# Relative attention with the value and output weights multiplied per head on the chip, and the heads added in PSUM

## The diff under test

In the preamble, before the tables are needed, PE turns the value weights of each head (8 transposes of 128x128), DVE copies them to a new buffer `v_turned` (128x1024), PE multiplies them with the output weights of the same head (8 matmuls, placed after the fourth head of `rel_k`), and DVE copies the products over the value weights in `a2_w`. From there on "v" of a head is x (Wv_h Wo_h). In the main block `share` leaves PE and ACT's `values` leaves ACT: PE multiplies the probabilities directly with that v, the tokens of the query as rows, in 4 matmuls of 128 columns in place of 2 of 256, and all 8 heads of a batch accumulate in the same two PSUM banks. DVE reads them once per batch, in `result`.

```diff
@@ preamble, tensor engine
+            pe.wait_ge(m.loaded["a2"], m.total["a2"])
+            pe.wait_ge(xT_moved, 2)
+            for h in range(H):
+                last = nc.tensor.transpose(m.psum[:, h // 4, h % 4 * P:(h % 4 + 1) * P], m.a2_w[:, 2, h * P:(h + 1) * P], m.ident[:, :])
+            last.then_inc(vT_ready, 1)
             pe.wait_ge(loaded, 32)
             for h in range(H):
+                if h == 4:
+                    pe.wait_ge(vT_moved, 1)
+                    pe.wait_ge(xT_moved, 4)
+                    for k in range(H):
+                        last = nc.tensor.matmul(m.psum[:, 2 + k // 4, k % 4 * P:(k % 4 + 1) * P], v_turned[:, k * P:(k + 1) * P], m.a2_out[:, k, :],
+                                                start=True, stop=True)
+                    last.then_inc(fold_ready, 1)
@@ preamble, vector engine
+            dve.wait_ge(vT_ready, 1)
+            nc.vector.tensor_copy(v_turned[:, :], m.psum[:, 0:2, :].rearrange("p b f -> p (b f)")).then_inc(vT_moved, 1)
+            dve.wait_ge(fold_ready, 1)
+            nc.vector.tensor_copy(m.a2_w[:, 2, :], m.psum[:, 2:4, :].rearrange("p b f -> p (b f)"))
@@ main block
-        ps_o = m.psum[:, 6, 0:SEQ]
-        ps_y = m.psum[:, 7, 0:PAIR * D]
+        ps_y = m.psum[:, 6:8, 0:D]
@@ main block, tensor engine
             def values(u, n, h):
                 pe.wait_ge(pT_ready, H * n + h + 1)
-                pe.wait_ge(o_moved, H * n + h + 1)
-                for kt in range(2):
-                    last = nc.tensor.matmul(ps_o, v[:, h, kt, :], pT[:, kt, :], start=(kt == 0), stop=(kt == 1))
-                last.then_inc(oT_ready, 1)
-
-            def share(u, n, h):
-                pe.wait_ge(o_moved, H * n + h + 2)
-                pe.wait_ge(y_used, H * n + h + 1)
-                for t in range(PAIR):
-                    last = nc.tensor.matmul(ps_y[:, t * D:(t + 1) * D], oT[:, h % 2, t * P:(t + 1) * P], m.a2_out[:, h, :], start=True, stop=True)
+                if h == 0:
+                    pe.wait_ge(y_used, n + 1)
+                for t in range(PAIR):
+                    for kt in range(2):
+                        last = nc.tensor.matmul(ps_y[:, t, :], pT[:, kt, t * P:(t + 1) * P], v[:, h, kt, :],
+                                                start=(h == 0 and kt == 0), stop=(h == H - 1 and kt == 1))
                 last.then_inc(y_ready, 1)
-            run(pe, [(0, scores), (3, positions), (-1, transposes), (4, projections), (-1, values), (-2, share)])
+            run(pe, [(0, scores), (3, positions), (-1, transposes), (4, projections), (-1, values)])
@@ main block, scalar engine
-            def values(u, n, h):
-                act.wait_ge(oT_ready, H * n + h + 1)
-                nc.scalar.activation(oT[:, h % 2, :], ps_o, ACT.Copy).then_inc(o_moved, 1)
-            run(act, [(0, exponentials), (3, positions), (4, projections), (-1, values)])
+            run(act, [(0, exponentials), (3, positions), (4, projections)])
@@ main block, vector engine
-            def share(u, n, h):
-                nc.vector.drain()
-                dve.wait_ge(y_ready, H * n + h + 1)
-                before = m.a2_b_out[:, :] if h == 0 else acc[:, :]
-                nc.vector.tensor_tensor(acc[:, :], ps_y, before, ALU.add).then_inc(y_used, 1)
+            def result(u, n, h):
                 if h == H - 1:
+                    nc.vector.drain()
+                    dve.wait_ge(y_ready, H * n + H)
+                    nc.vector.tensor_tensor(acc[:, :].rearrange("p (t f) -> p t f", t=PAIR), ps_y,
+                                            m.a2_b_out[:, :].rearrange("p (t f) -> p t f", t=PAIR), ALU.add).then_inc(y_used, 1)
                     nc.vector.drain()
                     residual_begin(nc, m, xn, n, acc[:, :], 1.0)
```

More of the change, by code:

```diff
@@ L1900, in relative_attention @@
         w_rel, positions = sb("w_rel", [96, 2, 1024]), sb("positions", [96, 2, 512])
+        v_turned = sb("v_turned", [P, H * P])
         loaded, tr_ready, rel_ready, rel_moved = (sem(k) for k in ("loaded", "tr_ready", "rel_ready", "rel_moved"))
+        xT_moved, vT_ready, vT_moved, fold_ready = (sem(k) for k in ("xT_moved", "vT_ready", "vT_moved", "fold_ready"))
         block = ctx.enter_context(nc.Block())
@@ L1935, in _ @@
                 dve.wait_ge(tr_ready, q + 1)
-                nc.vector.tensor_copy(m.XT[:, q * 512:(q + 1) * 512], m.psum[:, q, :])
+                nc.vector.tensor_copy(m.XT[:, q * 512:(q + 1) * 512], m.psum[:, q, :]).then_inc(xT_moved, 1)
+            dve.wait_ge(vT_ready, 1)
+            nc.vector.tensor_copy(v_turned[:, :], m.psum[:, 0:2, :].rearrange("p b f -> p (b f)")).then_inc(vT_moved, 1)
+            dve.wait_ge(fold_ready, 1)
+            nc.vector.tensor_copy(m.a2_w[:, 2, :], m.psum[:, 2:4, :].rearrange("p b f -> p (b f)"))
     with ExitStack() as ctx:
@@ L1948, in relative_attention @@
         pT = sb("pT", [P, PAIR, SEQ])
-        oT = sb("oT", [P, 2, SEQ])
         acc = sb("acc", [P, PAIR * D])
@@ L1953, in relative_attention @@
         names = ("xs_ready", "qk_ready", "q_ready", "v_ready", "v_moved", "pos_ready", "pos_moved", "s_ready", "s_used",
-                 "nmax_ready", "e_ready", "p_ready", "tr_ready", "pT_ready", "oT_ready", "o_moved", "y_ready", "y_used")
+                 "nmax_ready", "e_ready", "p_ready", "tr_ready", "pT_ready", "y_ready", "y_used")
         (xs_ready, qk_ready, q_ready, v_ready, v_moved, pos_ready, pos_moved, s_ready, s_used,
-         nmax_ready, e_ready, p_ready, tr_ready, pT_ready, oT_ready, o_moved, y_ready, y_used) = (sem(k) for k in names)
+         nmax_ready, e_ready, p_ready, tr_ready, pT_ready, y_ready, y_used) = (sem(k) for k in names)
         pos_written = [sem(f"pos_written{j}") for j in range(2)]
@@ L2109, in _ @@
             dve.sem_inc(s_used, 1)
-            dve.sem_inc(o_moved, 1)
             dve.sem_inc(y_used, 1)
@@ L2113, in _ @@
                 dve.sem_inc(pos_written[j], 16)
-            run(dve, [(0, maxima), (-1, transposes), (0, division), (4, projections), (-3, end), (-2, share)])
+            run(dve, [(0, maxima), (-1, transposes), (0, division), (4, projections), (-3, end), (-2, result)])
         @block.gpsimd
```

## The computation

```
Q = (q @ w_qs).reshape(B, L, H, Dk).transpose(0, 2, 1, 3) * scale
K = (q @ w_ks).reshape(B, L, H, Dk).transpose(0, 2, 1, 3)
V = (q @ w_vs).reshape(B, L, H, Dv).transpose(0, 2, 1, 3)
attn = einsum('bnqd,bnkd->bnqk', Q + rel_embed_bias, K)
attn_pos = relative_shift(einsum('bnqd,nkd->bnqk', Q + rel_pos_bias, rel_k))
a = softmax(attn + attn_pos, axis=-1)
out = einsum('bnqk,bnkd->bnqd', a, V)
return out.transpose(0, 2, 1, 3).reshape(B, L, H * Dv) @ w_out + b_out
```

## Baseline

| | us |
|---|---|
| median of 3 executions | 2553.79 |
| lowest and highest of them | 2549.93, 2562.5 |
| the profiled execution | 2568.21 |
| its span | 2566.4 |
| preamble, from its first PE instruction to the first projection | 1481.04 to 1506.34 |
| main block, to the last DVE instruction of its norm | 1506.34 to 1861.70 |

### Its profile

How to read it: one execution, slowest core, us unless ns; L and a number is a source line. 1 busy time by engine, 2 the same in 40 slices (tenths; PEclk the granted TensorE clock), 3 DMA queues, 4 the chain that set the end, 5 groups by cost and what they waited for, 6 DMA issues and landing times. The chain is left out here.

```text
span 2566.4 us, 40401 instructions
## 1 busy us (share of the span) xinstructions
PE 2127.1 (83%) x13860; PEld 1681.5 (66%) x13860; DVE 1467.1 (57%) x3930; ACT 1001.0 (39%) x2247; POOL 131.4 (5%) x191
## 2 busy tenths in 40 slices
PE   3578788669995884899799989999889987688876
PEld 1455455459992222899799958888689984455543
DVE  6644354655667998566522237777632228555537
ACT  1245344332222330222344445555444435234334
POOL 1100000110001001000000000000000000000000
PEclk9778677769997996899799989999989989566658
DMA  5000000000000000000000024433300000000000
GB/s 155 7 1 1 1 1 1 29 1 1 0 0 1 0 1 0 34 0 0 1 1 0 0 83 128 123 123 123 97 1 0 0 1 0 1 1 0 0 1 16
DMA packets 47126, 59.75 MB, mean 23 GB/s; under 512 B 7089, under 2 KB 44689, under 8 KB 46323
## 3 DMA queue, kind: packets, MB, share of 16 engines
q1 hardware_dynamic: 47023, 58.43, 7.4%
HBM read 32.20 MB, written 26.21 MB: 23 GB/s over the span
## 5 line engine op out<-in xcount | busy, mean ns | idle before, releaser
L701 ACT ACTIVATE m2a_hid<-psum,m_b 128x256 f32<-128x256 f32 x256 | 100.2, 474 | 114.7 <-PE psum L55 114.6
L701 ACT ACTIVATE m2b_hid<-psum,m_b 128x256 f32<-128x256 f32 x256 | 100.3, 474 | 113.9 <-PE psum L55 113.9
L686 PE MATMUL psum<-m_w,m2a_hid 128*128 128x128 f32 x1024 | 126.2, 278 | 0.0
L686 PE MATMUL psum<-m_w,m2b_hid 128*128 128x128 f32 x1024 | 125.8, 277 | 0.0
L719 DVE SCALAR_TENSOR_TENSOR m2b_acc<-psum,m2b_gates,m2b_acc 128x128 f32<-128x128 f32 x128 | 39.0, 346 | 147.9 <-PE psum L686 147.9
L719 DVE SCALAR_TENSOR_TENSOR m2a_acc<-psum,m2a_gates,m2a_acc 128x128 f32<-128x128 f32 x128 | 39.0, 346 | 147.3 <-PE psum L686 147.3
L686 PEld LDWEIGHTS psum<-m_w,m2a_hid 128*128 128x128 f32 x1024 | 122.2, 194 | 0.6
L686 PEld LDWEIGHTS psum<-m_w,m2b_hid 128*128 128x128 f32 x1024 | 121.8, 194 | 0.6
L2050 ACT ACTIVATE a_p<-a_p,a_nmax 128x256 f32<-128x256 f32 x128 | 64.0, 500 | 141.7 <-DVE a_nmax L2077 141.7
L1793 DVE TENSOR_REDUCE a_nmax<-psum 128x2 f32<-128x512 f32 x128 | 82.9, 687 | 48.7 <-PE psum L1634 48.6
L1056 DVE TENSOR_TENSOR_SCAN a1s_clamped<-a1s_clamp_coef,a1s_bounds 128x1024 f32<-128x1024 f32 x48 | 108.6, 2265 | 0.0
(11 more groups left out here) (608 smaller groups left out, 5687.6 us busy)
## 6 DMA issues: line engine op xcount, KB each, us to landing
a_scratch<-a_pos SPq DMA_DIRECT2D x64, 384.0 KB, 2.7
a_shifted<-a_scratch SPq DMA_DIRECT2D x64, 256.0 KB, 3.1
m_w<-in_m_w SPq DMA_DIRECT2D x1, 2048.0 KB
arena<-in_m_w SPq DMA_DIRECT2D x1, 2048.0 KB, 8.8
arena<-in_m_up SPq DMA_DIRECT2D x1, 1760.0 KB, 7.6
a_w<-in_a_w SPq DMA_DIRECT2D x1, 1536.0 KB, 7.5
out<-X SPq DMA_DIRECT2D x1, 1024.0 KB, 5.1
m_down<-in_m_down SPq DMA_DIRECT2D x1, 880.0 KB
```

The source lines that it names most:

```text
L686: last = nc.tensor.matmul(ps_y(e % 2)[:, t * D:(t + 1) * D], hid[:, e % 2, c * SEQ + t * P:c * SEQ + (t + 1) * P], m.m2_w2[:, e, c, :], st ...
L701: last = nc.scalar.activation(hid[:, e % 2, c * SEQ:(c + 1) * SEQ], ps_up(e % 2)[:, c * SEQ:(c + 1) * SEQ], ACT.Gelu, bias=m.m2_b1[:, e * ...
```

## On the chip

Run time went down by 0.73%.

The changed kernel takes 2538.61 us, the median of 16 executions (2530.29 to 2554.64); the kernel before, run beside it, takes 2554.66, the median of 16 (2549.93 to 2570.23). The ratio is 0.9927 with a 95% interval of 0.9908 to 0.9945: 0.73% faster, or some 18.6 us, between 14 and 23.5 (the two medians as they stand lie 16.05 us apart). The forecast was 20.3 us less and 2533.5 us. The profiled execution took 2538.53 us, with a span of 2536.7.

The account below looks back on a forecast made before the run. PE's own queue was taken to bound the kernel. The terms -26.8 (`share`), 0, +6.4 (batch ends), -1.7 (tail) and +1.8 (preamble) sum to -20.3 us, a median of 2533.5 us, range 2522 to 2548.

Parts of the forecast that it names:

- three signs of being wrong: Slots 4.9 us or more with `positions` waiting for kk; 8 `values` passes over 1.0; batch ends costing over 2 each.
- PE sets the pace, and `share` comes off it: Main block: PE's queue sets the pace; `share`, 0.44 us a slot, leaves it in 61 slots, -26.8 us.
- `values` in halves costs nothing: Main block, PE: 8 passes of 128 columns take the same 0.87 us as 4 of 256; term 0.
- ACT's copy and DVE's addition cost nothing: Main block slots: removing both gains 0, as ACT and DVE each stand still for longer than that.
- The chain through ACT: Rival, main block: late kk holds PE's `positions`; slots of 4.92, some 56 lose 0.15, 8.4 us; chance 0.13.
- The wait at a batch's end: Seven batch ends: new `values` wait for DVE's read, +11.6 us, less 5.2 of hidden DVE work; net +6.4.
- The tail: After the last head's `values`: DVE's read follows directly, so acc ends earlier, -1.7 us.
- The preamble: Before the main block: 8 transposes free in PE's gap before the tables, 16 product passes cost 1.8; term +1.8 us.
- The rival with a chance of 0.07: Preamble: PE's clock rises early as its idle gap is halved; price 3.2 us, sum -23.5, 2530; chance 0.07.

Follow-up runs that it names:

- the two runs on the gap: Changed kernel, 8 transposes moved behind the wait for the tables: preamble 27.70 us, execution 2539.81; kernel before, 8 transposes added in its gap: preamble 22.92, execution 2559.27.

## Afterwards

### Why the prediction was right, step by step

None of its three signs of being wrong came: the slots are 4.80 us, 8 narrow passes take 0.89, and a batch's end costs 1.69.

*PE sets the pace, and `share` comes off it.* Right. 61 slots by 0.41 are 25 us; the forecast 26.8 less what `values` took more. The run with DVE's additions shows that the fold alone gives it.

*`values` in halves costs nothing.* Right in kind: 0.89 against 0.87 us, so 61 x 0.025 = 1.5 us over the layer where I took 0. That is 0.11 us a pass; the weight load of 0.191 us does not set the spacing. The Trainium skill, page "TensorE: Matmul & The Clock Gate", section "Back-to-back issue gap", by which I had worked out an estimate of 0.16 us a pass, is not borne out for this type.

*ACT's copy and DVE's addition cost nothing.* Right for DVE: putting its addition back leaves the slot at 4.80. No run put ACT's copy to `oT` back by itself.

*The chain through ACT.* It did not become the pace. But the reasoning on it was mis-sized: I let its lateness cost every slot (56 slots by 0.15). The two runs with longer ACT show that it costs every second one, less the 0.14 to 0.24 us that the load's running ahead hides. A copy of some 0.4 us in each head, far more than the 0.07 us of slack, cost 4.5 us.

*The wait at a batch's end.* Right, and the largest term that is given back: 7 x 1.69 = 11.8 us against 11.6, less 4.8 (I had 5.2, from one batch end; the mean over seven is 0.69) that it hides: **+7.0** against +6.4. Two details that were estimates were as put: 0.09 us between copy and read (1555.03 to 1555.12), and 0.06 until PE starts (1555.54 to 1555.60). Moving the read takes it away, and spreading the rest takes away what it hid.

*The tail.* -1.72 against -1.7.

*The preamble.* This is the step that failed: +1.8 forecast, -1.63 measured. The fold passes took the 1.79 that I put; what failed is "since the gap's work is transposes at 0.50 and no row shows them raise it there". They do: the tables start at full clock, which gives 2.99 us of the 3.4 that I was off (-1.63 - 1.8); the other 0.43 is the earlier landing of the tables, which is no part of the change. The rival with a chance of 0.07 is what happened, at about its price of 3.2. It is settled by the two runs on the gap.

The sum in the layer: -26.8 + 1.5 + 7.0 - 1.7 - 1.6 = -21.6, and the layer shows -21.65. The forecast of -20.3 came near because two errors cancelled in part, and that was luck: the preamble 3.4 us better, `values` and the batch's end 2.1 us worse. The timed gain of 14 to 23.5 us is too wide a range to tell -20.3 from -21.65.

### What to carry to other kernels

An accumulation that stays in the same PSUM banks over a loop ties the first matmul of the next round to the read of the last: look at where that read stands in its engine's order, read at once, and put the work behind it into slots of their own; here that was worth 11.85 us on top of the change. When a step is taken off the engine that sets the pace, ask of each part of the edit whether it takes columns off that engine: the fold did; the addition in PSUM did not, and with the norm left as it was it cost 4.24 us. A slack worked out for a chain across slots is to be followed over two slots before it is multiplied by their count.

### What was not expected of the hardware

Eight transposes of 1.9 us in a gap of 3.2, which themselves ran at the lower level of TensorE's clock (1.2 GHz, 0.50), had the higher one (2.4 GHz) granted when the next work began, in each of 7 profiles; with the gap idle the clock stayed at 0.50 for another 4.8 to 6.2 us of work, in each of 3. In the 7 the only work of PE between the layer's start and the rise was transposes. In the kernel before, adding such work that is of no use shortened the preamble by 2.38 us.

A weight load that waits costs PE less than it waits: waits of 0.36 and 0.54 us lengthened the slot by 0.12 and 0.40. And the same program ahead of the layer took 9.84 us more in one profiled execution than in another, half of what was to be measured.
